# Weights laid out by the host, their half-precision parts made from SBUF

### Which function is being tuned?

```python
# S = 2048 rows, D = 256, H = 16 heads, Dh = 128, R = 8 factors
n = layernorm(x)
k, q, v = (einsum('ihd,bpd->biph', W, n) for W in (W_K, W_Q, W_V))
scores = einsum('biph,biqh->biqp', k, q)          # causal: p <= q
attn = softmax(where(causal, scores, -1e10) / sqrt(Dh))
z = einsum('biqp,biph->biqh', attn, v)
x = x + einsum('df,bqf->bqd', W_O, z_flat)        # W_O is [D, H * Dh]
x = x + einsum('btd,rde->bte', layernorm(x), factors) / sqrt(R) + bias
```

### What was edited?

The host gives one tensor `weights` of [16, 128, 4, 256] in place of W_Q, W_K, W_V and W_O: for each head the four matrices with the contracted dimension on the partitions. One transfer of 512 KB loads a head in place of four of 128 KB. Pieces wqk and wvo, with their eight 128x128 float32 transposes a head, are gone from TensorE; slots 2 and 6 have no piece. ScalarE scales the weights in place in SBUF and copies them to the `hi` part, and GpSimd makes the `lo` part by a subtraction in SBUF. W_Q, W_K and W_V are made together in slot 2 (768 columns), W_O in slot 6 (256 columns).

```diff
-    PIECES = [("max", 0), ("spread", 0), ("wqk", 0), ("k", 0), ("q", 0), ("k", 1), ("wvo", 0), ("q", 1)]
+    PIECES = [("max", 0), ("spread", 0), ("wqkv", 0), ("k", 0), ("q", 0), ("k", 1), ("wo", 0), ("q", 1)]
...
 # SyncE
-                for j, w in enumerate((w_q, w_k, w_v)):
-                    sp.dma_start(w_raw[:, j, :], w[bass.ds(head, 1)].rearrange("i h d -> h (i d)")).then_inc(w_loaded, 16)
-                sp.dma_start(w_raw[:, 3, :].rearrange("p (k h) -> p k h", k=KD),
-                             wo_dram[:, :, bass.ds(head, 1), :].rearrange("p k i h -> p k (i h)")).then_inc(w_loaded, 16)
+                sp.dma_start(w_raw[:, :, :], w_all[head]).then_inc(w_loaded, 16)
...
 # GpSimd
+            def wqkv_lo_half(count):
+                pool.wait_ge(wqkv_hi_ready, count)
+                nc.gpsimd.tensor_tensor(out=w_lo[:, :, :], in0=w_raw[:, 0:3, :], in1=w_hi[:, :, :],
+                                        op=ALU.subtract).then_inc(wqkv_lo_ready, 1)
+            def wo_lo_half(count, hp):
+                pool.wait_ge(wo_hi_ready, count)
+                nc.gpsimd.tensor_tensor(out=wo_lo[:, hp, :], in0=w_raw[:, 3, :], in1=wo_hi[:, hp, :],
+                                        op=ALU.subtract).then_inc(wo_lo_ready, 1)
...
             def slot(it, k):
+                if weights_of(it, k, WQKV):
+                    wqkv_lo_half(head_count(it, k) + 1)
+                if weights_of(it, k, WO):
+                    wo_lo_half(head_count(it, k) + 1, 1 - hpar(k))
                 if exists(it, k):
                     # p_lo of tile k
...
 # TensorE
-                elif what in ("wqk", "wvo"):
-                    for b in range(4):
-                        last = nc.tensor.transpose(m_ps[:, b * P:(b + 1) * P],
-                                                   w_raw[:, 2 * (what == "wvo") + b // 2, (b % 2) * P:(b % 2 + 1) * P],
-                                                   ident32[:, :])
...
+                    if k % QT == WQKV + 1:
+                        pe.wait_ge(wqkv_hi_ready, head_count(it, k) + 1)
+                        pe.wait_ge(wqkv_lo_ready, head_count(it, k) + 1)
...
 # ScalarE, before p_hi of tile k - 1 in slot k
+            def wqkv_hi_half(count):
+                act.wait_ge(piece_lo_done, made((count - 1) * NP + WQKV))
+                for m in range(3):
+                    nc.scalar.mul(w_raw[:, m, :], w_raw[:, m, :], w_scale[:, m:m + 1]).then_inc(wqkv_scaled, 1)
+                act.wait_ge(wqkv_scaled, 3 * count)
+                nc.scalar.copy(w_hi[:, :, :], w_raw[:, 0:3, :]).then_inc(wqkv_hi_ready, 1)
+            def wo_hi_half(count, hp):
+                nc.scalar.mul(w_raw[:, 3, :], w_raw[:, 3, :], w_scale[:, 3:4]).then_inc(wo_scaled, 1)
+                act.wait_ge(wo_scaled, count)
+                nc.scalar.copy(wo_hi[:, hp, :], w_raw[:, 3, :]).then_inc(wo_hi_ready, 1)
...
 # VectorE
-                if what in ("wqk", "wvo"):
-                    for m in range(2):
-...
-                        last = v.scalar_tensor_tensor(lo, m_ps[:, m * D:(m + 1) * D], w_scale[:, i:i + 1], hi,
-                                                      ALU.mult, ALU.subtract)
```

More of the change, by code:

```diff
@@ L28, with preln_attention_ffn @@
 EXPONENT_BITS = 0x7F800000
-def preln_attention_ffn(nc, x, w_k, w_q, w_v, w_o, factors, bias, out):
+def preln_attention_ffn(nc, x, w_all, factors, bias, out):
     S, D = x.shape[1], x.shape[2]
-    H, Dh = w_k.shape[0], w_k.shape[1]
+    H, Dh = w_all.shape[0], w_all.shape[1]
     R = factors.shape[0]
@@ L66, in preln_attention_ffn @@
     assert NP == QT
-    WQK, WVO = (PIECES.index((w, 0)) for w in ("wqk", "wvo"))
+    WQKV, WO = (PIECES.index((w, 0)) for w in ("wqkv", "wo"))
     PT = 4
@@ L105, in pieces_before, with counted, made, weights_of @@
         return it * (2 * NP) + (NP * (k // QT + 1) + k % QT)
-    PLAIN = 2
+    def counted(kinds, n):
+        return sum(n // NP + (j < n % NP) for j, (what, c) in enumerate(PIECES) if what in kinds)
+    def made(n):
+        return counted(("max", "spread", "k", "q", "v"), n)
     def rounded(n):
-        return n // NP * (NP - PLAIN) + max(n % NP - PLAIN, 0)
+        return counted(("k", "q", "v"), n)
     def pieces_rounded(it, k, j):
-        return it * rounded(2 * NP) + rounded(NP * (k // QT + 1) + j + 1)
+        return rounded(pieces(it, k, j))
     def rounded_before(it, k):
-        if 2 * it + k // QT + 1 >= H:
-            return rounded(NP * H)
-        return it * rounded(2 * NP) + rounded(NP * (k // QT + 1) + k % QT)
+        return rounded(pieces_before(it, k))
     def piece_of(it, k):
-        return None if 2 * it + k // QT + 1 >= H else k % QT
+        if 2 * it + k // QT + 1 >= H or k % QT in (WQKV, WO):
+            return None
+        return k % QT
+    def weights_of(it, k, which):
+        return k % QT == which and exists(it, k) and 2 * it + k // QT + 1 < H
+    def head_count(it, k):
+        return 2 * it + k // QT + 1
     def exists(it, k):
@@ L182, in preln_attention_ffn @@
         w_raw = sb("w_raw", [P, 4, D], F32)
-        w_hi = sb("w_hi", [P, 3, KD, P], F16)
-        w_lo = sb("w_lo", [P, 3, KD, P], F16)
+        w_hi = sb("w_hi", [P, 3, D], F16)
+        w_lo = sb("w_lo", [P, 3, D], F16)
         wo_hi = sb("wo_hi", [P, 2, D], F16)
@@ L248, in head0_place @@
                 return (2 * c + (what == "q")) % 4
-            return NC if what == "wvo" else "mzom"[c] if what == "v" else "m"
+            return "mzom"[c] if what == "v" else "m"
         def head0_bank(j):
@@ L255, in head0_before @@
         def head0_before(j):
-            needs = WVO + 1 if PIECES[j][0] == "v" else WQK + 1 if PIECES[j][0] in "kq" else 0
-            return max([needs] + [i + 1 for i in range(j) if head0_place(i) == head0_place(j)])
+            return max([0] + [i + 1 for i in range(j) if i not in (WQKV, WO) and head0_place(i) == head0_place(j)])
         def ffn_banks(i):
@@ L286, in preln_attention_ffn @@
         scale_step = sem("scale_step")
+        wqkv_scaled = sem("wqkv_scaled")
+        wqkv_hi_ready = sem("wqkv_hi_ready")
+        wqkv_lo_ready = sem("wqkv_lo_ready")
+        wo_scaled = sem("wo_scaled")
+        wo_hi_ready = sem("wo_hi_ready")
+        wo_lo_ready = sem("wo_lo_ready")
         piece_full = sem("piece_full")
@@ L315, in preln_attention_ffn @@
         out_dram = out.rearrange("b (t p) d -> p (b t) d", p=P)
-        wo_dram = w_o.rearrange("(k p) (i h) -> p k i h", p=P, h=Dh)
         f_dram = factors.rearrange("r (k p) e -> p r k e", p=P)
@@ L353, in _ @@
             sp.dma_start(bias_row[:, :], bias.rearrange("(a d) -> a d", a=1).broadcast_to([P, D])).then_inc(f_loaded, 16)
-            sp.wait_ge(piece_full, WVO + 1)
+            sp.wait_ge(wqkv_lo_ready, 1)
+            sp.wait_ge(wo_lo_ready, 1)
             load_weights(1)
@@ L369, in slot @@
                         sp.dma_start_transpose(dst[:, pt, 0:n, :], src[:, pp, 0:n * P]).then_inc(read[pt], 16)
-                if k % QT == WVO + 2 and k < SLOTS and not (2 * it + k // QT + 2 >= H):
-                    sp.wait_ge(piece_full, pieces(it, k, WVO))
+                if k % QT == WO + 2 and k < SLOTS and not (2 * it + k // QT + 2 >= H):
+                    sp.wait_ge(wqkv_lo_ready, head_count(it, k) + 1)
+                    sp.wait_ge(wo_lo_ready, head_count(it, k) + 1)
                     load_weights(it * 2 + (k // QT + 2))
@@ L392, in _ @@
                                     pattern=[[-1, P]], channel_multiplier=1).then_inc(consts_ready, 1)
+            def wqkv_lo_half(count):
[6 more added lines that the diff above has]
+                                        op=ALU.subtract).then_inc(wo_lo_ready, 1)
             for c in range(NC):
                 newton(nc.gpsimd, pool, c, c * TPC, (c + 1) * TPC, X_SCALE)
+                if c == 1:
+                    wqkv_lo_half(1)
+                if c == 2:
+                    wo_lo_half(1, 0)
             pool.wait_ge(f_loaded, 32)
@@ L448, in piece @@
                         for kd in range(KD):
-                            last = mm(m_ps[:, :], wt[:, m, kd, :], xt[:, kd, c * BANK:(c + 1) * BANK],
+                            last = mm(m_ps[:, :], wt[:, m, kd * P:(kd + 1) * P], xt[:, kd, c * BANK:(c + 1) * BANK],
                                       start=(n == 0), stop=(n == 3 * KD - 1))
@@ L457, in piece @@
                             for kd in range(KD):
-                                last = mm(m_ps[:, b * P:(b + 1) * P], xt[:, kd, t * P:(t + 1) * P], wt[:, 2, kd, :],
+                                last = mm(m_ps[:, b * P:(b + 1) * P], xt[:, kd, t * P:(t + 1) * P], wt[:, 2, kd * P:(kd + 1) * P],
                                           start=(n == 0), stop=(n == 3 * KD - 1))
@@ L488, in head0_piece @@
                 if head0_before(j):
-                    pe.wait_ge(piece_lo_done, head0_before(j))
+                    pe.wait_ge(piece_lo_done, made(head0_before(j)))
+                if what in "kqv":
```

(71 more changed lines are left out.)

### What did one profiled run look like?

One profiled execution on the slowest core, in us unless ns is written; L12 is line 12 of the kernel. 1 busy time (PEld: TensorE's weight loads), 2 busy tenths in 40 slices (PEclk: granted clock), 3 DMA queues, 4 the chain that ended last, 5 costly groups with the idle time before them and its releaser, 6 DMA issues.

```text
span 1186.4 us, 31430 instructions
## 1 busy us (share of the span) xinstructions
PE 1132.3 (95%) x12104; PEld 841.7 (71%) x12104; DVE 932.1 (79%) x2584; ACT 750.9 (63%) x1068; POOL 598.2 (50%) x307
## 2 busy tenths in 40 slices
PE   6599999999999999999999999999999999999787
PEld 4357777777767768777777867777786867777565
DVE  6677878787787878878787877878787887877796
ACT  2366666666665666666666666666666666666653
POOL 1445555545454555545455554545454545455553
PEclk7999999999999999999999999999999999999999
DMA  5158878698787878788787788888887877977854
GB/s 167 38 96 149 140 141 144 126 145 133 136 140 128 145 122 153 139 147 139 144 136 143 137 139 141 142 142 143 141 137 135 141 139 144 136 128 131 136 106 109
DMA packets 591474, 159.50 MB, mean 134 GB/s; under 512 B 574816, under 2 KB 591328, under 8 KB 591328
## 3 DMA queue, kind: packets, MB, share of 16 engines
q1 hardware_dynamic: 591328, 157.49, 76.2%
HBM read 12.71 MB, written 2.10 MB: 12 GB/s over the span
## 4 chain that ended last, share of the span: by engine, by line
PE 82%; DVE 6%; POOL 4%; DMA 3%; ACT 3%; issue 2%; SPq 0%; ACTq 0%; POOLq 0%; DVEq 0%
PE m_ps L449 12%; PE z_ps L531 9%; PE s_ps L583 9%; PE s_ps L585 9%; PE s_ps L584 9%; PE z_ps L532 9%; PE z_ps L533 9%; PE m_ps L458 7%; POOL p_lo L412 4%; DMA pt_lo<-p_lo 2%; PE o_ps L601 2%; PE o_ps L603 2%; PE o_ps L602 2%; ACT p_hi L711 1%; PE s_ps L589 1%
## 5 line engine op out<-in xcount | busy, mean ns | idle before, releaser
L412 POOL TENSOR_TENSOR p_lo<-prob,p_hi 128x1280 f16<-128x1280 f32 (+15 forms) x256 | 573.1, 2254 | 541.6 <-ACT p_hi L711 296.0
L720 ACT ACTIVATE prob<-s_ps,exp_bias,c_score 128x1280 f32<-128x1280 f32 (+15 forms) x256 | 322.7, 1260 | 146.3 <-POOL p_lo L412 128.4
L531 PE MATMUL z_ps<-pt_hi,v_hi 128*128 128x128 f16 x2176 | 391.0, 219 | 16.4 <-DVE z_lo L963 8.7
L533 PE MATMUL z_ps<-pt_hi,v_lo 128*128 128x128 f16 x2176 | 391.0, 219 | 0.0
L532 PE MATMUL z_ps<-pt_lo,v_hi 128*128 128x128 f16 x2176 | 391.0, 219 | 0.0
L711 ACT CAST p_hi<-prob 128x1280 f16<-128x1280 f32 (+15 forms) x256 | 280.0, 1094 | 14.9 <-DMA pt_hi<-p_hi 13.6
L531 PEld LDWEIGHTS z_ps<-pt_hi,v_hi 128*128 128x128 f16 x2176 | 213.3, 98 | 36.8 <-issue 20.4
L583 PE MATMUL s_ps<-k_hi,q_hi 128*128 128x512 f16 (+3 forms) x640 | 222.7, 348 | 4.7 <-ACT prob L720 3.0
L532 PEld LDWEIGHTS z_ps<-pt_lo,v_hi 128*128 128x128 f16 x2176 | 213.2, 98 | 15.5
L584 PE MATMUL s_ps<-k_lo,q_hi 128*128 128x512 f16 (+3 forms) x640 | 222.8, 348 | 0.0
L585 PE MATMUL s_ps<-k_hi,q_lo 128*128 128x512 f16 (+3 forms) x640 | 220.3, 348 | 0.0
(11 more groups left out here) (138 smaller groups left out, 1788.7 us busy)
## 6 DMA issues: line engine op xcount, KB each, us to landing
pt_hi<-p_hi SPq DMA_TRANSPOSE x256, 3.6
pt_lo<-p_lo SPq DMA_TRANSPOSE x256, 3.7
acc<-in_L_attn_x SPq DMA_DIRECT2D x4, 512.0 KB, 5.7
w_raw<-in_L_attn_W_Q SPq DMA_DIRECT2D x16, 128.0 KB, 2.3
w_raw<-in_L_attn_W_K SPq DMA_DIRECT2D x16, 128.0 KB, 2.2
w_raw<-in_L_attn_W_V SPq DMA_DIRECT2D x16, 128.0 KB, 2.3
w_raw<-in_L_attn_W_O SPq DMA_DIRECT2D x16, 128.0 KB, 2.6
f_raw<-in_L_ffn_factors SPq DMA_DIRECT2D x1, 2048.0 KB, 12.2
```

The costliest lines, as they stand in the source:

```text
L412: nc.gpsimd.tensor_tensor(out=p_lo[:, pp, 0:w], in0=prob[:, pp, 0:w], in1=p_hi[:, pp, 0:w], op=ALU.subtract).then_inc(p_lo_ready, 1)
L531: mm(z_ps[:, 0:P], v_hi[:, hp, b, :], pt_hi[:, pt, b, :], start=(b == 0), stop=False)
L533: last = mm(z_ps[:, 0:P], v_lo[:, hp, b, :], pt_hi[:, pt, b, :], start=False, stop=(b == n - 1))
L720: nc.scalar.activation(prob[:, pp, 0:w], s_ps[:, :, :].rearrange("p b n -> p (b n)")[:, b0 * BANK:b0 * BANK + w], ACT.Exp, bias=exp_bias[: ...
```

### How fast was the old version?

| | before |
|---|---|
| median of 3 runs (lowest to highest) | 1191.52 us (1189.13 to 1193.4) |
| the profiled execution: its time, its span | 1188.52 us, 1186.4 us |
| PE busy | 1132.3 us (95%), 12104 matmuls |
| DVE busy | 932.1 us (79%) |
| ACT busy | 750.9 us (63%) |
| POOL busy | 598.2 us (50%) |
| DMA queue 1, share of 16 engines | 76.2%, 157.49 MB |
| chain that ended last, by engine | PE 82%, DVE 6%, POOL 4%, DMA 3%, ACT 3%, issue 2% |

### Did it help?

Run time went up by 4.8%.

The changed kernel takes 1247.42 us (median of 4 runs, 1246.44 to 1249.65) where the kernel before, run beside it, takes 1190.38 us (1189.13 to 1193.4). The ratio is 1.048, 95% interval 1.045 to 1.050: 57 us slower.

The account below looks back on a forecast made before the run. The prediction took TensorE to bound the kernel where the change acts: 1191.5 us, less 14 for the transposes, plus 42 of waiting for w_lo, gives 1219. It took 1217 us, 8 times in 10 between 1200 and 1228.

Parts of the forecast that it names:

- the sum: Whole kernel: 1191.5 us before, less 14 for removed transposes, plus 42 of TensorE standing still, gives 1219 us; 1217 taken.
- the gain: TensorE in the slots: 30 groups of four transposes leave its queue, 0.44 us each, 13 us gained.
- What bounds the kernel: In the 900 us body TensorE bounds the kernel, busy for 893.64 us at a granted clock of 1.00.
- The 1 us more: Before slot 0: the same transposes removed and VectorE's two small parts give perhaps 1 us more.
- The wait: Slot 3: TensorE's piece k0 stands still 2.8 us for GpSimd's w_lo; 15 heads lose 42 us.
- It returns in each head: GpSimd's lag recurs in 15 heads, since p_hi follows TensorE's piece of the same slot on ScalarE.
- The other side: Slot 3's wait lets transposes catch up, p_lo ends some 3 us earlier, 1178 us; faster by over 0.3% given 0.12.

### Why was the prediction right or wrong?

The prediction said slower, by a wait of TensorE for GpSimd's w_lo, and that is what happened. It gave 1217 us with an upper bound of 1228, and the kernel took 1247.4: 30 us more than the figure given. One term of the sum was missing, TensorE's clock, 26 us; the gain was also put 3.4 us too high.

- **What bounds the kernel.** Said: TensorE, in the 900 us body. Right: in most heads of the kernel before it is busy for 68.00 of 68.00 us.
- **The gain.** Said: 30 groups of four transposes at 0.44 us, 13 us. Right in size: a head without them lasts 67.17 us where it lasted 68.03 us, 0.86 us less, 12.9 us in 15 heads. The trace books them at 19.3 us of busy time, which overlaps the neighbours and isn't what they cost. The 1 us more that was hoped for ahead of slot 0 did not show: the first scores of slot 0 started at 46.03 us before and at 47.24 us in the changed kernel. As a whole the gain was 10.6 us, not 14, when w_lo, the low half of the next head's weights, was given to VectorE and TensorE no longer stood still for it (1179.4 us against 1190.0).
- **The wait.** Said: GpSimd makes w_lo only behind p_lo of slot 1 (the low half of that slot's probabilities), and TensorE, which needs w_lo for its next piece k0, stands still for 2.8 us in each of 15 heads, 42 us. Right: 45.7 us, 3.05 us a head. With w_lo moved ahead of that one p_lo, all work being kept, the wait fell to 9.7 us and the kernel to 1188.7 us, 59 us less.
- **It returns in each head.** Said: the lag isn't a chance backlog. Right: the wait was there 15 times out of 15, between 2.33 and 4.52 us.
- **The other side.** Said: the wait lets the transposes catch up, w_lo comes in time, 1178 us. This did not happen. In the changed kernel p_lo of slots 0 and 1 each still waited for a DMA transpose (2.56 and 0.97 us in a head of 72.7 us), and p_lo of slot 1 ended 1.7 us after the moment at which TensorE could have begun k0; in a head of the kernel before it ended 0.75 us after k0 began.
- **The step that failed: the sum** "1191.5 - 14 + 42 = 1219". It counted a wait of TensorE as lost time and no more, at the 1.00 that the granted clock had in the body before. After the wait the granted clock was at 1.2 GHz, half of full speed, in 12 of 15 heads: for 3.4 us in nine of them and for 6.8 us in three. TensorE worked for 47.6 us at that clock, of which half, 23.8 us, is lost. Against the kernel with w_lo on VectorE, which has the same 11976 matmuls and no such wait, TensorE was busy 26.0 us longer (1143.2 against 1117.2 us). With the wait filled by 14 matmuls that nobody needs, piece k0 still had to wait for w_lo or for the fillers, but the clock stayed up in 14 of 15 heads, and the kernel took 1224.5 us, 23 us less.

The main cause of the 57 us is thus GpSimd's order: w_lo, 1.64 us of work on the path of TensorE's next piece, stands behind a p_lo that can wait, as the kernel with the two exchanged took 59 us less. The order costs 43 us of standing still and 26 us of half clock, against 10.6 us that the missing transposes bring: 43 + 26 - 11 = 58 us, the difference of the two spans (1244.7 - 1186.4 = 58.3 us).

The trace of the kernel before already showed this term. Besides one of 5.1 us, two waits there were followed by a low clock, 2.63 us ahead of 57.85 us and 3.01 us ahead of 1125.31 us, and one of 2.29 us ahead of 1144.96 us was not. The 4 us behind each, in the kernel before (length, then the busy us of PE, PEld, DVE, ACT and POOL with the number of instructions; after them the granted clock, DMA share, GB/s):

```profile
57.85:61.85 4.00, 4.00 (x14) 1.95 (x15) 2.00 (x6) 0.17 (x1) 0.00 (x0) 0.57 0.02 4
1125.31:1129.31 4.00, 4.00 (x47) 3.88 (x48) 4.00 (x2) 0.41 (x1) 4.00 (x3) 0.67 0.61 115
1144.96:1148.96 4.00, 4.00 (x31) 2.77 (x32) 3.90 (x11) 3.31 (x5) 2.64 (x1) 1.00 0.43 81
```

The wait of 2.8 us that was foreseen lies between the two that were followed by a low clock. That trace could not say in how many of the 15 heads the clock would fall, but the sum should have had a term for it, and the range should have reached to where it falls in most of them.

### What carries over to other kernels?

Where TensorE is busy without a gap, a wait that is put into its queue costs its length and, if the clock falls, about half of the time at the lower clock again. Price both: here a trade that took 0.9 us a head off TensorE put 4.6 us a head on it (68.8 us in 15 heads). Ask of work that is handed to a less busy engine not how long it takes but what stands ahead of it in that engine's queue and what those items wait for: here 51% of GpSimd's time was in use, and one line's place in its program was worth 59 us. And do not take the busy time of overlapped instructions for what they cost: here the transposes were booked at 19.3 us, and the distance from one start to the next, 0.44 us a group or 13 us, was near the 12.9 us that a head's length gave back in 15 heads.

### What did the runs show of the hardware that had not been expected?

- TensorE's clock fell after waits as short as 2.0 us, but not after every longer one. In the changed kernel all nine waits for w_lo of 3.19 to 4.52 us were followed by a low clock, one of 2.83 us was not, and of the five of about 2.33 us three were (granted clock 0.57 to 0.65 in the 4 us behind, as in the first row) and two were not (1.00, as in the second; in these rows the granted clock is the third figure from the end). In the kernel with the fillers one wait of 2.0 us was followed by a granted clock of 0.64 (third row). In the kernel with w_lo on VectorE waits of 3.00 and 3.18 us near the end left it at 1.00 (fourth row, behind the 3.18 us). What decides between the two isn't shown. With w_lo moved up, one wait of 2.31 us and the others near 0.5 us left it at 1.00.

```profile
794.08:798.08 4.00, 3.91 (x21) 2.18 (x22) 0.53 (x1) 1.16 (x2) 0.00 (x0) 0.57 0.42 81
...
867.60:871.60 4.00, 3.92 (x31) 2.43 (x32) 1.73 (x6) 2.43 (x3) 0.65 (x1) 1.00 0.42 80
```

```profile
70.16:74.16 4.00, 4.00 (x12) 1.50 (x13) 0.97 (x3) 2.30 (x3) 0.52 (x1) 0.64 0.18 33
```

```profile
1122.33:1126.33 4.00, 4.00 (x32) 2.90 (x33) 3.90 (x12) 3.41 (x8) 1.97 (x1) 1.00 0.37 73
```

- The same subtraction of 768 columns, float32 less float16, took 1.64 us on GpSimd each time. On VectorE it took 0.96 us in the two heads in which GpSimd had no p_lo under way when it began, 1.25 to 1.33 us in eight, and 2.81 to 3.03 us in the last five, where it began beside one p_lo of GpSimd and ended beside the next. In those heads the second p_lo, of 896 columns, took 2.60 us, where it took 1.89 us in most heads:

```profile
737.25 2.81 DVE L1015 TENSOR_TENSOR w_lo<-w_raw,w_hi 128x768 f16<-128x768 f32 x1 [0.31 <-ACT w_hi L689]
...
739.21 2.60 POOL L445 TENSOR_TENSOR p_lo<-prob,p_hi 128x896 f16<-128x896 f32 x1
```

  That the two engines slowed each other is read from these times; no run tested it. The Trainium skill, page "GPSIMD Engine Reference", section "4.1 Engine selection", puts GpSimd at about twice VectorE's time for elementwise operations with two inputs. For this form it was 1.7 times VectorE's shortest (1.64 against 0.96 us), and 1.3 times the median of the 15 (1.31 us).
- A head with the same instructions lasted either a fixed time, with TensorE hardly ever idle, or about 2 us more, in the kernel before and with w_lo moved up or given to VectorE: with w_lo on VectorE 67.17 us for most heads up to 734 us, and 68.9 to 69.2 us for the four after. TensorE then stood still in slot 2 ahead of its product of probabilities and values. What starts such a stretch wasn't looked for.
